# Mixture-of-experts stage: gathers, turns and scatters of a batch quad moved ahead of the expert's matmuls, and the batch statistics moved behind the last expert

### Which function is being tuned?

```python
scores = softmax(einsum('bsd,ed->bse', x, router_w), axis=-1)
gate_vals, sel_idx = top_k(swapaxes(scores, 1, 2), capacity)      # 8 experts, 65 tokens each
tokens = x[b_idx, sel_idx]
h = gelu(einsum('becd,edh->bech', tokens, w1) + b1, approximate=False)
y = einsum('bech,ehd->becd', h, w2) + b2                          # 128 -> 512 -> 128
out = zeros_like(x).at[b_idx, sel_idx].add(y * gate_vals[..., None])
...
x = x + _L0_attn_a_ref(_layernorm(x), ...)
x = x + _L0_ffn_ref(_layernorm(x), ...)
x = x + _L0_attn_b_ref(_layernorm(x), ...)
x = x + _L0_ffn_ref(_layernorm(x), ...)
```

### What does the change do?

In the lists of VectorE and TensorE, the gathers, turns and scatters of step e are issued ahead of the expert products (TensorE) and of the eviction of the expert's output `y_out` (VectorE) of that step, where they were behind them. The gather schedule `GATHERS` moves units 4 to 7 one step later. The four one-hot pieces of a quad are issued by VectorE one at the head of the quad and then in steps 0, 2 and 4; before, in steps 0, 1, 2 and 4. On VectorE `select` and `bn` follow `turned` and `out` of their step, and `moments` stands behind the eviction of step 7 rather than ahead of it.

```diff
--- before.py
+++ after.py
@@ -2104,8 +2104,7 @@
 
 
         split = ((0, 3), (3, 5))
-        GATHERS = {0: (0,), 1: (1,), 2: (2,), 3: (3, 4), 4: (5, 6), 5: (7,), 6: (), 7: ()}
-        ONEHOTS = {0: 0, 1: 1, 2: 2, 4: 3}
+        GATHERS = {0: (0,), 1: (1,), 2: (2,), 3: (3,), 4: (4,), 5: (5, 6), 6: (7,), 7: ()}
         TURNS = {0: 0, 1: 1, 2: 2, 4: 3}
         OUTS = {2: 0, 4: 1, 5: 2, 6: 3}
         BEHIND = {3: 0, 5: 1, 6: 2, 7: 3}
@@ -2282,17 +2281,11 @@
 
             def quad(q):
                 u = q % 2
+                if q + 1 < NQ:
+                    onehot(q + 1, 1 - u, 0)
                 for e in range(NE):
-                    if e in ONEHOTS and q + 1 < NQ:
-                        onehot(q + 1, 1 - u, ONEHOTS[e])
-                    if e in BEHIND and q < NQ:
-                        select(q, BEHIND[e])
-                    if e in BEHIND and q > 0:
-                        bn(q - 1, BEHIND[e])
-                    if e == NE - 1 and q > 0:
-                        moments(q - 1)
-                    if q < NQ:
-                        y_out(q, e)
+                    if q + 1 < NQ and e % 2 == 0 and e // 2 + 1 < QB:
+                        onehot(q + 1, 1 - u, e // 2 + 1)
                     for unit in GATHERS[e] if q + 1 < NQ else ():
                         take(q + 1, unit)
                     if q > 0 and e in TURNS:
@@ -2300,6 +2293,14 @@
                         turned(q - 1, TURNS[e], 1)
                     if q > 0 and e in OUTS:
                         out(q - 1, OUTS[e])
+                    if e in BEHIND and q < NQ:
+                        select(q, BEHIND[e])
+                    if e in BEHIND and q > 0:
+                        bn(q - 1, BEHIND[e])
+                    if q < NQ:
+                        y_out(q, e)
+                if q > 0:
+                    moments(q - 1)
 
             onehot(0, 0, 0)
             for unit in range(8):
@@ -2382,12 +2383,6 @@
                     for j in range(NJH):
                         up(q, u, 0, j, False)
                 for e in range(NE):
-                    for j in range(NJH if q < NQ else 0):
-                        if e + 1 < NE:
-                            up(q, u, e + 1, j, True)
-                        elif q + 1 < NQ:
-                            up(q + 1, 1 - u, 0, j, True)
-                        down(q, e, j, q > 0)
                     for unit in GATHERS[e] if q + 1 < NQ else ():
                         gather(q + 1, unit)
                     if q > 0 and e in TURNS:
@@ -2395,6 +2390,12 @@
                         turn(q - 1, TURNS[e], 1)
                     if q > 0 and e in OUTS:
                         scatter(q - 1, OUTS[e])
+                    for j in range(NJH if q < NQ else 0):
+                        if e + 1 < NE:
+                            up(q, u, e + 1, j, True)
+                        elif q + 1 < NQ:
+                            up(q + 1, 1 - u, 0, j, True)
+                        down(q, e, j, q > 0)
 
             for unit in range(8):
                 gather(0, unit)
```

### Where does the old version spend its time?

One profiled execution on the slowest core, in us unless ns is written; L12 is line 12 of the kernel. 1 busy time (PEld: TensorE's weight loads), 2 busy tenths in 40 slices (PEclk: granted clock), 3 DMA queues, 4 the chain that ended last, 5 costly groups with the idle time before them and its releaser, 6 DMA issues. The chain is left out here.

```text
span 3449.0 us, 51677 instructions
## 1 busy us (share of the span) xinstructions
PE 3023.7 (88%) x17140; PEld 2009.3 (58%) x17140; DVE 2475.1 (72%) x5884; ACT 1751.7 (51%) x3844; POOL 1392.2 (40%) x1366
## 2 busy tenths in 40 slices
PE   5999975999872899999659998889799999999989
PEld 2555554888741444444548887689545555555556
DVE  4888876778664777776767775223499999999964
ACT  2444421433442699998324333235366666666644
POOL 2444421233322577777312333322144444444432
PEclk9999975999986899999769997569899999999999
DMA  3000002111032110100221100000000000000001
GB/s 115 1 1 1 1 22 86 38 38 36 8 115 83 35 31 26 31 26 16 86 71 51 53 1 27 1 1 1 1 1 1 1 1 1 1 1 1 1 13 38
DMA packets 106567, 91.43 MB, mean 27 GB/s; under 512 B 15373, under 2 KB 96147, under 8 KB 104000
## 3 DMA queue, kind: packets, MB, share of 16 engines
q1 hardware_dynamic: 104928, 87.31, 8.0%
q10 hardware_dynamic: 1376, 0.82, 0.1%
HBM read 57.66 MB, written 30.15 MB: 25 GB/s over the span
## 5 line engine op out<-in xcount | busy, mean ns | idle before, releaser
L2427 ACT ACTIVATE m_x_hT<-m_x_hid,wm_b 128x260 f32<-128x260 f32 x512 | 244.3, 478 | 374.4 <-PE m_x_hid L2366 374.4
L1319 POOL TENSOR_TENSOR c_tE<-c_tE,c_tDm 128x256 f32<-128x256 f32 x512 | 373.3, 730 | 138.7 <-ACT c_tE L1279 125.3
L1202 DVE TENSOR_REDUCE c_tM<-c_tpa 128x2 f32<-128x512 f32 x512 | 330.2, 682 | 131.2 <-PE c_tpa L1104 130.2
L1279 ACT ACTIVATE c_tE<-c_tpb 128x512 f32<-128x512 f32 x512 | 310.0, 607 | 43.1 <-PE c_tpb L1121 43.1
L2366 PE MATMUL m_x_hid<-m_x_xg,wm_w 128*128 128x260 f32 x1024 | 311.1, 386 | 1.7 <-DVE m_x_cols L2310 1.2
L2374 PE MATMUL m_x_yp<-m_x_hT,wm_w 128*128 128x260 f32 x1024 | 307.1, 383 | 0.0
L1655 POOL TENSOR_TENSOR b_wkv<-b_at,b_rec 128x512 f32<-128x512 f32 x128 | 163.3, 1276 | 306.0 <-DVE b_rec L1591 306.0
L1104 PE MATMUL c_tpa<-c_tK,c_Qm 96*128 96x256 f16 x1024 | 205.2, 283 | 49.7 <-DMA c_Qm<-aug_d 36.5
L1260 ACT ACTIVATE c_tDm<-wc_pos,c_LD 128x128 f32<-128x128 f32 x512 | 209.0, 411 | 20.7 <-PEq L96 20.7
L1121 PE MATMUL c_tpb<-c_Qm,c_tK 101*128 101x256 f16 x1024 | 198.7, 275 | 23.4 <-ACT c_tE L1279 23.3
L1649 POOL TENSOR_TENSOR b_dt<-b_er,b_bt 128x512 f32<-128x512 f32 x128 | 163.5, 1277 | 129.8 <-DVE b_er L1575 96.6
(11 more groups left out here) (349 smaller groups left out, 7663.5 us busy)
## 6 DMA issues: line engine op xcount, KB each, us to landing
m_x_ir<-idx_d SPq DMA_DIRECT2D x16, 1040.0 KB, 7.0
xn_d<-xn SPq DMA_DIRECT2D x32, 256.0 KB, 2.3
m_x_xs<-xn_d SPq DMA_DIRECT2D x16, 512.0 KB, 4.2
c_tK<-k_d SPq DMA_DIRECT2D x32, 192.0 KB
c_Qm<-q_d SPq DMA_DIRECT2D x128, 48.0 KB
wm_w<-in_m_w SPq DMA_DIRECT2D x2, 2048.0 KB, 9.3
gate_d<-c_pgate SPq DMA_DIRECT2D x16, 256.0 KB
q_d<-c_phi SPq DMA_DIRECT2D x32, 128.0 KB
```

The costliest lines, as they stand in the source:

```text
L1202: nc.vector.tensor_reduce(out=M[:, u % 2, 2 * h:2 * h + 2], in_=pa[:, h % 2], axis=AX.X, op=ALU.max).then_inc(s["max_done"], 1)
L1279: nc.scalar.activation(E[:, h % 8].rearrange("p a q -> p (a q)"), pb[:, h % 2, :], ACT.Exp).then_inc(s["exp_done"], 1)
L1319: nc.gpsimd.tensor_tensor(diag, diag, Dm[:, u % 2, h:h + 1, :].to_broadcast([P, 2, P]), ALU.mult).then_inc(s["dmul_done"], 1)
L2427: nc.scalar.activation(hT[:, e % 2, j, :], hid[:, c % 2, 0:QW], ACT.Gelu, bias=w["m_b1"][:, c:c + 1]).then_inc(s["gelu_done"], 1)
```

### How fast was the old version?

| | before |
|---|---|
| time, median of 3 runs | 3450.83 us (3443.66 to 3452.5) |
| profiled execution: its time, its span | 3450.83 us, 3449.0 us |
| TensorE matmul busy | 3023.7 us (88%) |
| VectorE busy | 2475.1 us (72%) |
| ScalarE busy | 1751.7 us (51%) |
| GpSimd busy | 1392.2 us (40%) |
| first pass over the experts | about 593 to 928 us of the span |
| second pass over the experts | about 1797 to 2130 us of the span |

### What was predicted before the run?

The prediction took TensorE to bound both expert stages. It added 29 us of seam pauses and 2 us for the clock to 3451 us, giving 3482 us, range 3469 to 3503.

### Faster or slower?

The edit cost 1.1% of the run time.

| | before | after |
|---|---|---|
| time, median | 3450.56 us (3443.66 to 3452.5) | 3485.14 us (3483.29 to 3485.77) |
| ratio, 95% interval | | 1.0106 (1.0093 to 1.0118) |
| profiled execution: its time, its span | 3450.83 us, 3449.0 us | 3477.65 us, 3475.9 us |
| first pass over the experts, first up product to last add into X | 593.51 to 925.50: 332.0 us | 591.68 to 940.27: 348.6 us |
| second pass | 1786.60 to 2118.86: 332.3 us | 1796.40 to 2144.94: 348.5 us |

The kernel became 34.6 us slower. In the profiled executions the two passes became 16.6 + 16.3 = 32.9 us longer; the second pass lies at 1786.60 to 2118.86 us of the span before, some 10 us earlier than the table of the page before has it.

The account below looks back on a forecast made before the run.

Parts of the forecast that it names:

- TensorE has no slack to give: Both expert stages: TensorE is busy 306.23 of 307 us and all 280 us, so every pause it gets is lost.
- Inside the steps the new order is a rotation that neither gains nor loses: Within a group of four samples: no operation is removed, mostly the same ring of work turned by one expert.
- The loss sits at the seam between two quads: Between groups: gather 0 now heads the group, waiting for one-hot 0 behind last eviction and moments; 29 us for two stages.
- Size of the pauses: Seams of a stage: 2.4 us at five with moments, 1.6 us at the first, 0.7 us at the last; 14.3 us.
- What the clock adds: Behind seam pauses: half clock should seldom follow; 2 us allowed in the likely case, up to 40 us if every seam.
- Start within 1 us: Start of each expert stage: its time stays within 1 us of that before.
- tail within 1 us: Tail of each expert stage: its time stays within 1 us of that before.
- The way to no loss: Expert blocks: each hides some 0.25 us of waiting the rotation removes; 128 give back 29 us, 3451 us; within 0.3% 0.10.

### Why was the prediction right, and which of its terms were off?

The prediction was 3482 us, slower by 31 us; measured were 3485.14 us, slower by 34.6 us.

**TensorE has no slack to give: right.** Before the change it was busy for all 280 us of a stretch inside a pass and VectorE for 77% of it, so each pause of TensorE had to show in the time. It did: the two passes became 32.9 us longer.

**Inside the steps the new order is a rotation that neither gains nor loses: right.** With everything of the change kept and only one-hot 0 (the one-hot rows that the first gather of the next quad needs) issued ahead of the last eviction, the kernel took 3452.44 us, and TensorE was idle for 0.14 of 41 us. And a quad whose clock does not fall takes 43.03 us both after the change and with only the seam changed in the old kernel.

**The loss sits at the seam between two quads: right, and this is the main cause.** VectorE works through its list in order, so one-hot 0 cannot start before the last eviction, which waits for TensorE's last down product, and the moments. TensorE's next instruction needs one-hot 0. The expert's products were ready, but they now stand behind gather 0 in TensorE's list, and TensorE sat idle. The Trainium skill states this of VectorE ("TensorE: Matmul & The Clock Gate", section "Architectural detail: the array is 16× 32×32, not 1× 128×128"): ScalarE and VectorE are strictly first in, first out. The timeline agrees, as one-hot 0 began at 669.17, right behind the last of the moments at 669.09, though its inputs were there: issued ahead of the last eviction, it ran at 664.53, and the eviction at 665.92. That one edit brought the kernel from 3485.14 us to 3452.44 us. The seam changed alone in the old kernel gave 3478.74 us, 1.0097 times the kernel before.

**Size of the pauses: right.** Predicted was a loss of 2.4 us where moments run, 1.6 us at the first seam and 0.7 us at the last, 14.3 us in a pass. The idle times shown are 2.15 us, 1.43 us and 0.58 us. What is lost at a seam is 0.16 us more, close to the 0.2 us that the forecast put down to TensorE's having run ahead. Evictions of the last expert, first before the change, then after it:

```profile
668.69 0.49 DVE L2221 TENSOR_SCALAR m_x_yT<-m_x_yp,wm_b 128x260 f32<-128x260 f32 x1 [0.58 <-PE m_x_yp L2374]
709.41 0.49 DVE L2221 TENSOR_SCALAR m_x_yT<-m_x_yp,wm_b 128x260 f32<-128x260 f32 x1 [0.51 <-PE m_x_yp L2374]
```

```profile
668.05 0.49 DVE L2220 TENSOR_SCALAR m_x_yT<-m_x_yp,wm_b 128x260 f32<-128x260 f32 x1 [1.31 <-PE m_x_yp L2375]
711.08 0.49 DVE L2220 TENSOR_SCALAR m_x_yT<-m_x_yp,wm_b 128x260 f32<-128x260 f32 x1 [1.31 <-PE m_x_yp L2375]
```

A quad took 40.72 us before and 43.03 us after: 2.31 us for a seam with moments. By the same evictions the first seam costs 1.59 us (625.74 to 668.05). The last one costs 0.79 us: from the end of quad 6's last down product to the end of quad 7's it took 36.21 us in place of 35.42 us. So a pass loses 1.59 + 5 x 2.31 + 0.79 = 13.9 us to pauses, against 14.3 us predicted. One reading behind the forecast was slightly off: the moments were put at 0.75 us, to 708.83, which is in no row, and in the changed kernel they took 0.71 us (668.46 to 669.17).

**What the clock adds: that it can add was right, the size was not.** The prediction allowed 2 us in all, reasoning that a lone pause of 2.4 us amid full work would seldom bring the clock down. It often did. The granted clock around two seams after the change, at 757.89 and 802.54:

```profile
755.00:758.00 3.00, 0.85 (x5) 0.44 (x4) 2.18 (x11) 0.48 (x1) 0.92 (x1) 0.97 0.00 0
758.00:761.00 3.00, 3.00 (x12) 2.55 (x11) 2.42 (x9) 0.11 (x1) 1.08 (x2) 0.50 0.00 0
761.00:764.00 3.00, 3.00 (x14) 2.46 (x13) 1.27 (x5) 1.55 (x4) 1.58 (x2) 0.96 0.00 0
```

```profile
800.00:803.00 3.00, 0.85 (x7) 0.45 (x6) 2.53 (x12) 0.47 (x1) 1.27 (x1) 1.00 1.05 276
803.00:806.00 3.00, 3.00 (x19) 2.68 (x17) 3.00 (x12) 1.03 (x3) 0.73 (x2) 1.00 0.02 6
```

The pause is the same 2.15 us and TensorE's work is the same on both sides, and yet the clock went to 0.50, that is 1.2 GHz, behind the first and stayed at 1.00, 2.4 GHz, behind the second. From the seam at 757.89 to the one at 802.54 it took 44.65 us, rather than the 43.03 us behind an undisturbed seam: one fall costs about 1.6 us, and over all six 1.62 to 1.69 us. In the profiled execution it fell behind 3 of the 5 long seams of each pass (at 713.19, 757.89 and 845.57 in the first). Six falls make 10 us, five times the allowance. The forecast had both parts of this term wrong: falls were to be rare, and its upper bound of 40 us for 14 seams took each at almost 3 us. The DMA burst of 276 GB/s beside the second seam does not decide it alone: with the seam alone changed in the old kernel the clock fell behind a pause that had 137 GB/s beside it. How many falls the timed executions had is not on record. That the clock falls behind one such pause and not behind another fits the Trainium skill, "TensorE: Matmul & The Clock Gate", section "What's actually happening", by which what watches TensorE's activity is free-running and does not start anew with the kernel.

With the moments back ahead of the eviction the pauses were 1.4 us, the clock stayed at 1.00 behind all twelve of them, and the kernel took 3467.82 us. Against the changed kernel the two profiled passes are 12.8 us shorter: 10 x 0.73 = 7.3 us by shorter pauses and 10.0 us by the six falls, less 4.4 us by which their tails, from the last down product on, are longer. The times differ by 17.3 us, or 15.5 us by the ratios 1.0106 and 1.0061; where the 2.7 to 4.5 us between these and the profiled passes lie is not shown.

**Start within 1 us: right; tail within 1 us: wrong by about 1 us.** Pauses and falls sum to 2 x 13.9 + 10.0 = 37.9 us, and the passes grew by 32.9 us, so 5 us came back. From the first up product to the last eviction of the first quad it took 34.46 us before (593.51 to 627.97) and 34.06 us after (591.68 to 625.74), 0.4 us less in each pass. The tail, from the end of the last down product to the last add into X, took 17.8 us before (907.67 to 925.50) and 15.9 us after (924.35 to 940.27), and was 2.3 us shorter in the second pass. Of the 1.9 us, 0.8 us is the last eviction: it started 1.19 us behind the last down product before, with the moments ahead of it, and 0.40 us after. With one-hot 0 early and the moments still behind that eviction, the tail was 0.8 us shorter as well. The other 1.1 us fits the clock, which was not tried by itself: it was 0.50 from 912 to 918 us before, and 0.82 and 0.62 in the two stretches of 3 us from 930 to 936 us after. With only the seam changed in the old kernel the same tail took 15.1 us in the first pass, at full clock throughout, and 16.9 us in the second, where the clock fell. Tail and clock were off in opposite directions, so the sum came out closer than its terms, and that much of its closeness is luck.

**The way to no loss**, small waits hidden in every step that the rotation would remove, did not exist. With one-hot 0 early, where they would have shown, a quad took 41.07 us against 40.72 us before, which the turn's 0.42 us of waiting at the seam can account for, and the kernel was at 1.0017 (1.0001 to 1.0033) times the time before, not faster.

### What carries over to other kernels?

When one engine is busy all the time, look at the seams of the software pipeline before the steps: turning a loop body by one place was free inside here (43.03 us a quad with the steps turned or not) and puts another pair of instructions face to face at its ends. For each head of an iteration ask what its first instruction waits for, and where that producer stands in its own engine's in-order list; here one operation of 0.9 us, issued one step earlier, was worth 33 of the 35 us lost by the medians, or 31 us by the ratios to runs side by side (1.0106 and 1.0017, of 3450 us). Price a pause by its length and by what the clock does behind it, as the second part came to over a third of the first here (10 us beside 28 us).

### What did the runs show of the hardware?

A single pause of TensorE of 2.15 us, with full work on both sides, brought its clock to half in 6 of 10 cases after the change and in 7 of 10 with the seam alone changed. Pauses of 1.43 us did so in none of 16 (twelve with the moments early, and the first seam of each pass in the other two kernels). A fall cost 1.62 to 1.69 us, so ten pauses cut from 2.15 to 1.43 us took 7 us of waiting and with it 10 us of half clock out of the two passes.
